# Weight-scale rows spread by a DRAM round trip, and the rounding's subtraction done by TensorE, in a decoder layer

**Trace summary.** How to read it: one execution, slowest core, us unless ns; L and a number is a source line. 1 busy time by engine, 2 the same in 40 slices (tenths; PEclk the granted TensorE clock), 3 DMA queues, 4 the chain that set the end, 5 groups by cost and what they waited for, 6 DMA issues and landing times.

```text
span 133.5 us, 1805 instructions
## 1 busy us (share of the span) xinstructions
PE 98.0 (73%) x553; PEld 73.0 (55%) x553; DVE 113.3 (85%) x222; ACT 80.4 (60%) x170; POOL 69.4 (52%) x98
## 2 busy tenths in 40 slices
PE   4629999899999999899994954235659718452980
PEld 4528573589787888689872832122335414121870
DVE  0568799897999998668468799999999999999972
ACT  4067686739389882395753660994496564838650
POOL 8878988874399700043704810687119446283100
PEclk9975799999999986999999999555555995965589
DMA  3899003233000000000000000000000110101012
GB/s 82 304 359 229 29 0 120 61 85 95 0 5 0 0 5 0 0 0 0 5 0 0 0 0 0 0 0 2 0 0 0 44 39 0 39 0 57 24 39 79
DMA packets 6090, 5.68 MB, mean 43 GB/s; under 512 B 1505, under 2 KB 5473, under 8 KB 6081
## 3 DMA queue, kind: packets, MB, share of 16 engines
q1 hardware_dynamic: 4800, 4.13, 9.7%
q0 software_dynamic: 544, 1.44, 3.6%
q10 hardware_dynamic: 736, 0.00, 0.3%
HBM read 4.53 MB, written 1.05 MB: 42 GB/s over the span
## 4 chain that ended last, share of the span: by engine, by line
PE 40%; DVE 21%; issue 13%; POOL 11%; ACT 10%; DMA 3%; SPq 0%; DVEq 0%; ACTq 0%; POOLq 0%
PE bank L406 7%; PE bank L430 7%; POOL wgu_sb L296 5%; ACT w_big L715 4%; PE bank L543 3%; PE bank L393 3%; DMA x_sb<-in_x_dram 3%; DVE t_sb L1140 3%; DVE area L1128 3%; PE bank L443 3%; PE bank L496 3%; PE bank L419 3%; PE bank L610 3%; DVE t_scale L1152 2%; DVE stats L964 2%
## 5 line engine op out<-in xcount | busy, mean ns | idle before, releaser
L346 POOL TENSOR_TENSOR area<-area,wsb_gu 128x352 f32<-128x352 f32 x16 | 17.2, 1097 | 15.6 <-ACT area L820 15.6
L496 PE MATMUL bank<-qguT,qxT 128*128 128x352 bf16 x64 | 15.5, 392 | 5.2 <-DVE x_sb L1096 3.2
L286 POOL TENSOR_TENSOR rstd<-veps,neg_half 128x4 f32<-128x4 f32 x4 | 5.0, 1238 | 24.4 <-DVE veps L980 24.3
L543 PE MATMUL bank<-qwdT,qtT 128*128 128x256 bf16 x48 | 9.2, 345 | 8.5 <-ACT qtT L712 8.5
L964 DVE BATCH_NORM_STATS2 stats<-x_sb 128x6 f32<-128x256 f32 x24 | 8.7, 414 | 6.0 <-DMA x_sb<-in_x_dram 4.7
L715 ACT ACTIVATE t_big<-t_sb,t_inv 128x704 bf16<-128x704 f32 x8 | 7.0, 879 | 10.6 <-DVE t_inv L1157 10.6
L496 PEld LDWEIGHTS bank<-qguT,qxT 128*128 128x128 bf16 x64 | 7.3, 119 | 10.6 <-DVE x_sb L1096 3.6
L532 PE MATMUL bank<-identb,qt 128*128 128x128 bf16 x48 | 5.5, 273 | 8.7 <-DVE qt L1172 8.5
L543 PEld LDWEIGHTS bank<-qwdT,qtT 128*128 128x128 bf16 x48 | 5.0, 117 | 11.4 <-ACT qtT L712 10.2
L393 PE MATMUL bank<-wqkvT,z1T 128*128 128x384 f32 (+1 forms) x32 | 10.9, 497 | 0.0
L532 PEld LDWEIGHTS bank<-identb,qt 128*128 128x128 bf16 x48 | 4.0, 121 | 11.8 <-issue 8.8
(11 more groups left out here) (133 smaller groups left out, 269.3 us busy)
## 6 DMA issues: line engine op xcount, KB each, us to landing
out_dram<-x_sb SPq DMA_DIRECT2D x8, 128.0 KB, 1.7
wd_sb<-in_L_ffn_w_down_dram SPq DMA_DIRECT2D x2, 352.0 KB, 5.5
x_sb<-in_x_dram SPq DMA_DIRECT2D x2, 256.0 KB, 3.5
x_sb<-in_x_dram SPq DMA_DIRECT2D x1, 512.0 KB, 6.7
ctx_sb<-in_ctx_dram SPq DMA_DIRECT2D x1, 512.0 KB
wqkv_sb<-n_L_attn_weight_qkv_dram SPq DMA_DIRECT2D x1, 384.0 KB, 4.9
wproj_sb<-_L_attn_weight_proj_dram SPq DMA_DIRECT2D x1, 256.0 KB
wgu_sb<-in_L_ffn_w_gate_dram,idx_sb POOLq DMA_INDIRECT x6
```

What stands on the lines that cost most here:

```text
L346: gp.tensor_tensor(sg[:, n % 2, cols], sg[:, n % 2, cols], wsb_gu[:, 1, cols], ALU.mult).then_inc(sg_scaled, 1)
L496: last = pe.matmul(bank[FFN_BANKS[k][a]][:, 0:FH], qxT[:, n, c, :], qguT[:, c, a, k * FH:(k + 1) * FH], start=(c == 0), stop=(c == KC - 1))
L543: last = pe.matmul(bank[b][:, 0:HID], qtT[:, n % 2, t, :], qwdT[:, t, :], start=(t == 0), stop=(t == FT - 1))
```

**Old kernel.**

| what | value |
|---|---|
| time, median of 3 runs | 133.82 us (133.51 to 134.12) |
| profiled execution, time and span | 135.36 us and 133.5 us |
| busy share of TensorE, VectorE, ScalarE, GpSimd | 73%, 85%, 60%, 52% |
| mean granted TensorE clock | 0.834 of full speed |
| longest links of the chain of waits | TensorE 40%, VectorE 21%, issue 13%, GpSimd 11%, ScalarE 10% |

**Computes.**

```python
def _fp8(x):
    return x.astype(jnp.float8_e4m3fn).astype(jnp.float32)
def _reorder_quantize_x(x, idx):
    scale = jnp.max(jnp.abs(x)) / GLOBAL_DIV
    xr = (x / scale)[:, idx]
    scale_x = jnp.max(jnp.abs(xr), axis=1, keepdims=True) / FP8_MAX
    qx = _fp8(xr / scale_x)
    return (qx, scale_x, scale)
def _qlinear(qx, scale_x, scale, W, idx, out_idx=None):
    Wr = W[:, idx]
    w_scale = jnp.max(jnp.abs(Wr), axis=1, keepdims=True) / FP8_MAX
    qw = _fp8(Wr / w_scale)
    y = qx * scale_x @ (qw * w_scale).T * scale
    ...
qx, sx, sc = _reorder_quantize_x(xf, up_reorder_index)
g = _qlinear(qx, sx, sc, w_gate, up_reorder_index, out_idx=down_reorder_index)
u = _qlinear(qx, sx, sc, w_up, up_reorder_index, out_idx=down_reorder_index)
t = jax.nn.silu(g) * u
qt, st, sct = _reorder_quantize_x(t, down_reorder_index)
y = _qlinear(qt, st, sct, w_down, down_reorder_index)
```

**Patch.** The 14 selector matmuls and the four copies that took their results out of PSUM go. The row of scales is stored to a DRAM scratch by SyncE's queue and read back three times with a broadcast over the partitions. For z and t, VectorE no longer forms the difference: it makes max(big, least) in place, then v x inverse + big in f32, and TensorE transposes big by the bf16 identity and the sum by a negative f32 identity into the same PSUM accumulation, so that PSUM holds the transposed difference in f32. The separately scaled v (ScalarE for t, GpSimd for z) goes. Gate, up, SiLU and its scaling work on whole 704-column tiles across two PSUM banks, the dummy matmuls near the end go, and the order of all engines in the FFN loop changes.

```diff
+            NW = 2 * FT + KC
+            sp.wait_ge(w_row_out, 1)
+            sp.dma_start(w_row_dram.rearrange("(i j) -> i j", j=P), w_row[0:NW, :]).then_inc(w_row_stored, 16)
+            sp.wait_ge(w_row_stored, 16)
+            for a in range(2):
+                sp.dma_start(wsb_gu[:, a, :], w_row_dram[a * FPAD:a * FPAD + FF].partition_broadcast(P)
+                             ).then_inc(wsb_in, 16)
+            sp.dma_start(wsb_d[:, :], w_row_dram[2 * FPAD:2 * FPAD + HID].partition_broadcast(P)
+                         ).then_inc(wsb_in, 16)
...
             def scale_silu(n):
 
-                for k in range(2):
-                    cols = slice(k * FH, (k + 1) * FH)
-                    gp.wait_ge(silu_done, 2 * n + k + 1)
-                    gp.tensor_tensor(sg[:, n % 2, cols], sg[:, n % 2, cols], wsb_gu[:, 1, cols],
-                                     ALU.mult).then_inc(sg_scaled, 1)
+                gp.wait_ge(silu_done, n + 1)
+                if n >= 2:
+                    gp.wait_ge(t_sum_ready, n - 1)
+                gp.tensor_tensor(sg[:, n % 2, :], sg[:, n % 2, :], wsb_gu[:, 1, :], ALU.mult).then_inc(sg_scaled, 1)
...
-            for n in range(NT + 1):
-                if n == 1:
-                    inverse_deviation(2, 1, veps3_ready, rstd3_ready)
-                if n == 2:
-                    z_over_scale(1)
+            scale_silu(1)
+            scale_silu(2)
+            inverse_deviation(2, 1, veps3_ready, rstd3_ready)
+            for n in range(2, NT):
                 if n + 1 < NT:
                     scale_silu(n + 1)
                 if 3 <= n:
                     add_output(n - 3)
+            add_output(NT - 3)
...
-            def scales_row(u):
-
-                def spread(b, at, i, cols):
-                    return pe.matmul(bank[b][:, at:at + cols], row_pick[0:2 * FT + KC, i, :],
-                                     w_row[0:2 * FT + KC, 0:cols], start=True, stop=True)
-
-                if u < 2:
-                    for t in range(4):
-                        last = spread(2 + u, t * P, u * FT + t, P)
-                elif u == 2:
-                    for a in range(2):
-                        spread(2, a * (FF - 512), a * FT + 4, P)
-                        last = spread(2, a * (FF - 512) + P, a * FT + 5, FLAST)
-                else:
-                    for t in range(KC):
-                        last = spread(3, t * P, 2 * FT + t, P)
-                last.then_inc(wsb_ps, 1)
-
...
+            def rounded_T(h, part):
+
+                lo, hi, b, at = Z_PARTS[h][part]
+                pe.wait_ge(z_sum_ready, hi)
+                for j in range(lo, hi):
                     for c in range(KC):
-                        last = pe.transpose(bb[:, k * P:(k + 1) * P],
-                                            qx[:, h * SEQ + j, c * P:(c + 1) * P], identb[:, :])
-                        k += 1
+                        out_T = bank[b][:, at + ((j - lo) * KC + c) * P:at + ((j - lo) * KC + c + 1) * P]
+                        pe.matmul(out_T, z_big[:, j, c * P:(c + 1) * P], identb[:, :], start=True, stop=False)
+                        last = pe.matmul(out_T, z_sum[:, j, c * P:(c + 1) * P], minus_ident[:, :], start=False, stop=True)
                 last.then_inc(qxT_ps, 1)
-            def gate_or_up(n, a, k):
-
-                for c in range(KC):
-                    last = pe.matmul(bank[FFN_BANKS[k][a]][:, 0:FH], qxT[:, n, c, :],
-                                     qguT[:, c, a, k * FH:(k + 1) * FH],
-                                     start=(c == 0), stop=(c == KC - 1))
+            def gate_or_up(n, a, b):
+
+                for k in range(2):
+                    for c in range(KC):
+                        last = pe.matmul(bank[b + k][:, 0:FH], qxT[:, n, c, :], qguT[:, c, a, k * FH:(k + 1) * FH],
+                                         start=(c == 0), stop=(c == KC - 1))
                 return last
...
             def up(n):
-                for k in range(2):
-                    if n >= 1:
-                        pe.wait_ge(t_ready, 2 * (n - 1) + k + 1)
-                    gate_or_up(n, 1, k).then_inc(up_ps, 1)
+                if n >= 1:
+                    pe.wait_ge(t_ready, n)
+                gate_or_up(n, 1, UP_BANK).then_inc(up_ps, 1)
 
             def activations_T(n):
-                if n >= 1:
-                    pe.wait_ge(qtT_out, n)
-
-                parts = ((0, FT, QT_BANK),) if n < NT - 1 else ((0, FT // 2, QT_BANK), (FT // 2, FT, 4))
-                for k, (lo, hi, b) in enumerate(parts):
-                    pe.wait_ge(qt_ready, n + k + 1)
-                    bb = bank[b][:, :].bitcast(BF16)
+                pe.wait_ge(qtT_out, n) if n >= 1 else pe.wait_ge(x2_ready, 4)
+                for part, (lo, hi) in enumerate(((0, FT),) if n < NT - 1 else QT_PARTS):
+                    pe.wait_ge(t_sum_ready, n + part + 1)
                     for t in range(lo, hi):
-                        last = pe.transpose(bb[:, t * P:(t + 1) * P], qt[:, n % 2, t * P:(t + 1) * P], identb[:, :])
+                        out_T = qt_both[:, t * P:(t + 1) * P]
+                        pe.matmul(out_T, t_big[:, n % 2, t * P:(t + 1) * P], identb[:, :],
+                                  start=True, stop=False)
+                        last = pe.matmul(out_T, t_sum[:, n % 2, t * P:(t + 1) * P], minus_ident[:, :],
+                                         start=False, stop=True)
                     last.then_inc(qtT_ps, 1)
 
...
             up(1)
-            pe.wait_ge(x2_ready, 4)
+            gate(3)
+            pe.wait_ge(t_tails_ready, 2)
             for n in range(1, NT + 1):
-                if n + 2 < NT and n + 2 != SEQ:
-                    gate(n + 2)
+                activations_T(n - 1)
+                if n + 1 == SEQ:
+                    gate(SEQ + 1)
                 if n + 1 < NT:
                     up(n + 1)
                 if n + 2 == SEQ:
-                    pe.wait_ge(x2_ready, 4)
-                    rounded_T(1, 0, QX_BANKS[1][0])
-                    rounded_T(1, 1, QX_BANKS[1][1])
-                    gate(n + 2)
-                if n == NT - 1:
-                    pe.wait_ge(g1_ready[0], NT)
-                    keep_busy(WARM_UP_LAST, 0)
-                activations_T(n - 1)
-                if n == NT - 1:
-                    keep_busy(WARM_UP_LAST, 0)
+                    rounded_T(1, 0)
+                    gate(SEQ)
+                if n + 1 == SEQ:
+                    pe.wait_ge(qxT_out, 4)
+                    rounded_T(1, 1)
                 down(n - 1)
+                if 3 <= n and n + 3 < NT:
+                    gate(n + 3)
 
 
...
             def silu(n):
                 if n % SEQ == 0:
                     act.wait_ge(z_scale_ready, n // SEQ + 1)
-                for k in range(2):
-                    act.wait_ge(g1_ready[k], n + 1)
-                    if n >= 2:
-                        act.wait_ge(t_ready, 2 * (n - 2) + k + 1)
-                    act.activation(sg[:, n % 2, k * FH:(k + 1) * FH], g1[:, n % 2, k * FH:(k + 1) * FH],
-                                   ACT.Silu, scale=z_scale[:, n:n + 1]).then_inc(silu_done, 1)
-
-            def t_over_scale(n):
+                act.wait_ge(g1_ready, n + 1)
+                if n >= 2:
+                    act.wait_ge(t_ready, n - 1)
+                act.activation(sg[:, n % 2, :], g1[:, n % 2, :], ACT.Silu, scale=z_scale[:, n:n + 1]
+                               ).then_inc(silu_done, 1)
+
+            def t_magnitude(n):
 
                 act.wait_ge(t_inv_ready, n + 1)
                 if n >= 2:
-                    act.wait_ge(qt_ready, n - 1)
-                magnitude(t_big[:, n % 2, :], t_sb[:, n % 2, :], t_inv[:, n, 1:2]).then_inc(t_big_ready, 1)
-                for k in range(2):
-                    cols = slice(k * FH, (k + 1) * FH)
-                    copy(t_val[:, n % 2, cols], t_sb[:, n % 2, cols], scale=t_inv[:, n, 0:1]).then_inc(t_val_ready, 1)
+                    act.wait_ge(qtT_ps, n - 1)
+                magnitude(t_big[:, n % 2, 0:FF], t_sb[:, n % 2, :], t_inv[:, n, 1:2]).then_inc(t_big_ready, 1)
+
+            def output_scale(n):
                 copy(o_scale[:, n:n + 1], t_scale[:, n, 0:1], scale=z_scale[:, n:n + 1]).then_inc(o_scale_ready, 1)
 
             def t_T(n):
                 if n >= 2:
                     act.wait_ge(down_ps, n - 1)
-                parts = ((0, FT, QT_BANK),) if n < NT - 1 else ((0, FT // 2, QT_BANK), (FT // 2, FT, 4))
-                for k, (lo, hi, b) in enumerate(parts):
-                    act.wait_ge(qtT_ps, n + k + 1)
+                for part, (lo, hi) in enumerate(((0, FT),) if n < NT - 1 else QT_PARTS):
+                    act.wait_ge(qtT_ps, n + part + 1)
...
-            for n in range(NT + 1):
-                if n == 1:
-                    deviations(1)
-                if n == 2:
-                    z_over_scale(1)
-                if 1 <= n and n + 1 < NT:
```

(232 more changed lines are left out.)

83 lines of the change are left out of this document (29 added, 54 removed).

**Effect.** The edit cost 4.0% of the run time.

The changed kernel is slower: the ratio to the kernel before is 1.040, with a 95% interval of 1.034 to 1.046 (medians of ten runs 140.55 and 134.33 us). The executions of one kernel spread by some per cent, so all ratios here are taken from the fast ones alone, while medians and ranges are of all.

A forecast was written before the change was run, and what follows sets the result against it. VectorE was taken to bound the FFN loop. Seven tiles gain 6.5 us and the second half's z 1.3; the selector saving and the first half's z, 1 us each, cancel: net 7.8, giving 126.0 us, range 121.5 to 131.0.

The forecast's parts named there:

- VectorE's work falls by what is taken from it: VectorE per tile: half sums (1.13 us) and difference (1.15) go; rounding (likely 1.0) and magnitude pass (0.4) come.
- VectorE sets the pace, so its saved work is saved time: FFN loop: VectorE is busy 14.79 of 15 us, TensorE only 8.46, so VectorE's savings shorten the kernel.
- An f32 pass costs 0.118 us at full clock: TensorE: 40 f32 passes over 128 columns took 4.73 us, 0.118 each; at half clock an estimated 0.24.
- The forecast's check that TensorE stays below VectorE: FFN loop, per tile: TensorE's 3.4 us plus 1.4 for six f32 passes make 4.8 us, under VectorE's 5.1.
- The first half's z costs 1 us more on the path and the selector matmuls give back 1: Before the loop: eight f32 passes for z cost 1 us; dropping 14 selector matmuls saves 1.6, counted as 1.
- A tile gains 0.95 us, over seven tiles: FFN loop: VectorE's savings, with about 0.1 us from whole tiles, gain 0.95 of 6.05 us per tile, 6.5 in all.
- The ring as the way to slower: FFN loop: ScalarE copies transposed tile n - 1 before tile n's magnitude; 6.3 us a tile, kernel about 136; slower 0.09.

**Why the prediction was wrong.**

The main cause: the f32 passes by which TensorE now makes the subtraction take 0.28 us at full and 0.53 us at half clock, where 0.12 and 0.24 were reckoned, and in ScalarE's in-order queue two pieces of work that VectorE needs (the deviations of the second half's rows, and the magnitude of tile 3) stand behind the copies out of PSUM that wait for these passes. The kernel became 4.0% slower; with only the second pass made narrow (bf16 in place of f32, the subtraction left out) it took 130.35 us, 3.2% faster than before; with only the two pieces moved ahead of the copies it was 0.5% faster than before; with both it took 129.51 us, no better, within the noise, than with the narrow pass alone. So it is one cause, seen from two ends.

Point by point:

- VectorE's work falls by what is taken from it. Right: the forecast took 7.8 us from it, and its busy time fell by 7.9, of which 7.64 us in the FFN's loop. The new magnitude pass cost 0.34 us (0.4 was put) and the rounding 0.95 (1.0).
- VectorE sets the pace, so its saved work is saved time. This step failed. In the loop VectorE idles 17.80 us where it idled 4.96. It was busy 92% of the old loop because nearly all that it needed was ready; the change put the needed things later. Of the idle time 8.0 us lie in the three rounds between the row maxima of tiles 1 and 4, through which the second half enters, where it was 0.3 before. 2.60 us were lost where VectorE waits for the second half's deviations, and 2.04 us where it waits for tile 3's magnitude. In both cases ScalarE was idle and held at the head of its queue by a copy of transposes that TensorE had not finished. With the narrow second pass, and the same work on VectorE, the idle time fell to 10.11 us, and with the two pieces moved ahead to 13.50.
- An f32 pass costs 0.118 us at full clock. This term was mis-sized. The figure came from a row that said 40 pieces in 4.73 us, but the profile counts instructions and an f32 matmul is two; the program's 20 transposes took 0.24 us each. Measured, a pass of the change takes 0.28 us at full and 0.53 at half clock. The six of a tile cost 1.7 or 3.2 us, not 1.4 at half clock, and with the bf16 passes the transposes take 2.0 to 3.8 us in place of 0.81. The forecast's check that TensorE stays below VectorE (3.4 + 1.4 = 4.8 us a tile against 5.1) reads 3.4 + 3.2 = 6.6 us with the measured pass at half clock, and fails there.
- The first half's z costs 1 us more on the path and the selector matmuls give back 1. The trace shows about 2.7 us for the eight pairs (66.6 to 69.3 us) against 0.6 for the eight transposes before. The DRAM round trip alone was worth 1.9 us, and the changed kernel did come 1.8 us earlier to the last projections of the second half (60.3 against 62.1 us); the z pairs took all of it, so the loop starts at 71.75 us as before. From these projections to the loop it takes 9.67 us before, 11.45 us in the changed kernel and 9.95 us with the narrow second pass: of the 1.8 us that the pairs cost on the path, 1.5 are the width of the f32 passes.
- A tile gains 0.95 us, over seven tiles. The steady period fell from 6.05 to 5.34 us, 0.71. But only the last rounds run at that period, three intervals that gained 1.5 us together. The rounds in which the second half enters are bound by other waits, and they carry the loss: 4.6 us between tiles 1 and 2 and between tiles 3 and 4.
- The ring as the way to slower: ScalarE copies tile n - 1's transposes before it makes tile n's magnitude (put at 6.3 us a tile). It exists, and it is what sets the new period; the chain of the changed kernel runs through it once per tile:

```profile
121.93 0.14 issue
122.06 0.22 PE psum L514
...
124.32 0.04 ACT qtT L689
124.36 0.67 issue
125.02 0.88 ACT t_big L692
125.93 0.35 DVE t_big L1123
126.31 0.96 DVE t_sum L1132
127.27 0.14 issue
127.41 0.22 PE psum L514
```

From pass to pass it takes 127.41 - 122.06 = 5.35 us. In the steady rounds, at full clock, it is shorter than the old 6.05 us. The same dependency bit where nobody priced it, at the second half's entry, where the passes are slow (half clock after TensorE stood idle for 3.2 us) and other work stands behind the copy.

What stays open: the first two maxima come 0.86 and 1.29 us later than before, measured from the start of the loop and from each other. Whole-tile steps one after the other and a rounding that is done in its own tile's round, no longer in the next, would do that, and 0.86 and 0.60 us are lost with the narrow pass too; no run took them apart. The changed kernel with the two orders mended is still behind the DRAM round trip alone (0.995 against 0.986), so the rewriting of the rounding itself gained nothing with f32 passes. What each of the two moved pieces is worth alone isn't shown. Nor is the part of the clock: dummy matmuls in TensorE's wait of 3.2 us kept it full for tile 0's passes, but from 92 to 106 us it was then 0.63 in place of 0.76, and the kernel took 141.07 us, no less than the changed one; why it falls later is not known.

**What to carry to other kernels.**

Before work is moved from the busiest engine to another, list for each in-order queue what stands behind an entry that waits for the moved work; an engine that was 92% busy turns idle if the things it needs come later. Price a matmul by its start-to-start time per program matmul, not per record: with f32 operands a matmul had two records here. And read the gain of a loop by its rounds: here three intervals in steady state gained 1.5 us, and two rounds in which the second half enters lost 4.6.

**What the runs showed of the hardware.**

- An f32 transpose-and-accumulate over 128 columns cost 0.28 us at full clock, the bf16 one beside it 0.06: a factor of about five.
- ScalarE held ready work for 3.1 us behind a copy that was not ready (means at 86.13, deviations at 89.25 us). The Trainium skill, page "TensorE: Matmul & The Clock Gate", section "Architectural detail: the array is 16× 32×32, not 1× 128×128", says that the queues of ScalarE and VectorE are strictly first in, first out; the trace agrees.
- VectorE's two-column scaling of the row maxima takes 0.23 us when GpSimd is idle, and otherwise ends with GpSimd's instruction:

```profile
118.33 0.79 DVE L1114 TENSOR_SCALAR t_scale<-fp_div,t_max 128x2 f32<-128x2 f32 x1
...
129.02 0.23 DVE L1114 TENSOR_SCALAR t_scale<-fp_div,t_max 128x2 f32<-128x2 f32 x1
```

```profile
118.36 0.73 POOL L355 TENSOR_TENSOR x_sb<-o,x_sb 128x256 f32<-128x256 f32 x1
```

The first ends at 119.12 us, GpSimd's addition at 119.09. In all eight rows of this scaling it is so: five end within 0.04 us of a GpSimd instruction, and three, with GpSimd idle, take 0.23 us. The Trainium skill, page "SBUF — State Buffer", section "Who interferes with whom", says that such a VectorE instruction, when it can run in a two-port mode, and a GpSimd instruction exclude each other for the whole of an instruction; this row agrees, though the trace doesn't show in which mode the scaling runs. In the changed kernel that is 0.33 to 0.76 us in each of the five tiles.
